# VectorE reads score maxima one tile ahead in the first feed-forward half, with at most two score groups per tile

## What was changed

The lists of score groups are laid out anew: no tile of `feed_1` has more than two uses ahead of it, 24 score groups stand in `feed_1` where there were 26, and attention steps 1 and 2 have two groups each. The first two uses each wait for the projection tile that held their own bank. In `feed_1` VectorE reads the maxima of tile j, then makes the halves and the layer norm part of tile j - 1, then the low half of a turned layer norm tile.

```diff
--- before.py
+++ after.py
@@ -63,12 +63,12 @@
     return [("S", g) for g in groups]
 
 
-FEED_AT = {0: S(0), 1: S(1, 2), 2: S(3, 4), 3: S(5), 4: [("G", 0)] + S(6), 5: S(7, 8), 6: S(9), 7: S(10, 11), 8: S(12),
-           9: S(13), 10: [("G", 1)] + S(14, 15), 11: S(16, 17), 12: S(18, 19, 20), 13: S(21), 14: S(22, 23, 24), 15: S(25)}
+FEED_AT = {0: S(0, 1), 1: S(2, 3), 2: S(4, 5), 3: S(6), 4: [("G", 0)] + S(7), 5: S(8, 9), 6: S(10), 7: S(11, 12), 8: S(13),
+           9: S(14), 10: [("G", 1)] + S(15), 11: S(16), 12: S(17, 18), 13: S(19), 14: S(20, 21), 15: S(22, 23)}
 FEED_USES = [u for j in sorted(FEED_AT) for u in FEED_AT[j]]
-STEP_USES = {s: S(25 + s) for s in range(1, 19)}
+STEP_USES = {s: S(25 + s) for s in range(3, 19)}
+STEP_USES.update({1: S(24, 25), 2: S(26, 27), 20: [("G", 3)]})
 STEP_USES[5].append(("G", 2))
-STEP_USES[20] = [("G", 3)]
 USES = FEED_USES + [u for s in sorted(STEP_USES) for u in STEP_USES[s]]
 NU = len(USES)
 assert sorted(USES) == sorted([("S", g) for g in range(NG)] + [("G", qt) for qt in range(TT)])
@@ -850,7 +850,8 @@
                 ps = score_ps[u % 2]
                 if u == 0:
                     pe.wait_ge(stacked, 16 * STACK_DMAS * (i + 1))
-                    pe.wait_ge(qkv_low, QKV * (i + 1))
+                if u < 2:
+                    pe.wait_ge(qkv_low, QKV * (i + 1) - 1 + u)
                 if NU * i + u >= 2:
                     pe.wait_ge(maxed, NU * i + u - 1)
                 if kind == "G":
@@ -1086,20 +1087,26 @@
                 dve.scalar_tensor_tensor(w_lo[:, m, k], qkvo_stage[:, m, k], gs[:, m, k:k + 1], w_hi[:, m, k],
                                          ALU.mult, ALU.subtract).then_inc(low_split, 1)
 
+            def hidden_parts(f, j, last_item):
+                dve.wait_ge(gelu_done, FJ * f + j + 1)
+                if j == 0 and not last_item:
+                    dve.wait_ge(stacked, 16 * STACK_DMAS * (f + 2))
+                dve.tensor_scalar(g_hi[:, j], probs[:, j % 2], scale[:, 4:5], None,
+                                  ALU.mult).then_inc(g_high, 1)
+                dve.wait_ge(g_high, FJ * f + j + 1)
+                dve.scalar_tensor_tensor(g_lo[:, j], probs[:, j % 2], scale[:, 4:5], g_hi[:, j],
+                                         ALU.mult, ALU.subtract).then_inc(g_low, 1)
+
             def feed_1(f, last_item=False):
-                for j in range(FJ):
-                    if not last_item:
-                        ahead(f + 1, j)
-                    dve.wait_ge(gelu_done, FJ * f + j + 1)
-                    if j == 0 and not last_item:
-                        dve.wait_ge(stacked, 16 * STACK_DMAS * (f + 2))
-                    dve.tensor_scalar(g_hi[:, j], probs[:, j % 2], scale[:, 4:5], None,
-                                      ALU.mult).then_inc(g_high, 1)
-                    dve.wait_ge(g_high, FJ * f + j + 1)
-                    dve.scalar_tensor_tensor(g_lo[:, j], probs[:, j % 2], scale[:, 4:5], g_hi[:, j],
-                                             ALU.mult, ALU.subtract).then_inc(g_low, 1)
-                    if not last_item:
-                        z_rows(f + 1, Z_STATS.get(j), Z_NORM.get(j))
+                for j in range(FJ + 1):
+                    if j < FJ and not last_item:
+                        reads(f + 1, j)
+                    if j > 0:
+                        hidden_parts(f, j - 1, last_item)
+                        if not last_item:
+                            z_rows(f + 1, Z_STATS.get(j - 1), Z_NORM.get(j - 1))
+                    if j < FJ and not last_item:
+                        z_low(f + 1, j)
 
             def z_rows(i, stats, normed):
 
@@ -1110,10 +1117,12 @@
                 if normed is not None:
                     norm(n + normed, 0, xn[:, normed % 2], xn[:, normed % 2], z_ready)
 
-            def ahead(i, j):
+            def reads(i, j):
 
                 for u in feed_uses(j):
                     score_read(i, u)
+
+            def z_low(i, j):
                 if j in Z_TURN:
                     low(i, ("z", Z_TURN[j]))
 
@@ -1217,7 +1226,8 @@
                     for j in range(QKV):
                         z_rows(i, Z_TAIL_STATS.get(j), Z_TAIL_NORM.get(j))
                     for j in range(FJ):
-                        ahead(i, j)
+                        reads(i, j)
+                        z_low(i, j)
                         z_rows(i, Z_STATS.get(j), Z_NORM.get(j))
                 u = len(FEED_USES)
                 for s in range(STEPS):
```

## The program it belongs to

```python
def block(x, gate_score, Wq, bq, Wk, bk, Wv, bv, Wo, bo, W1, b1, W2, b2, gamma1, beta1, gamma2, beta2):
    B, T, C = x.shape                                   # 16, 512, 512
    h = layernorm(x, gamma1, beta1)
    Q = (h @ Wq + bq).reshape(B, T, 16, 32).transpose(0, 2, 1, 3)
    K = (h @ Wk + bk).reshape(B, T, 16, 32).transpose(0, 2, 1, 3)
    V = (h @ Wv + bv).reshape(B, T, 16, 32).transpose(0, 2, 1, 3)
    scores = jnp.einsum('bhqd,bhkd->bhqk', Q, K) / np.sqrt(32)
    scores = jnp.where(causal, scores, -jnp.inf)
    attn = jax.nn.softmax(scores, axis=-1)
    ctx = jnp.einsum('bhqk,bhkd->bhqd', attn, V).transpose(0, 2, 1, 3).reshape(B, T, C)
    x1 = x + (ctx @ Wo + bo)
    h2 = layernorm(x1, gamma2, beta2)
    x2 = x1 + jax.nn.gelu(h2 @ W1 + b1, approximate=False) @ W2 + b2
    return x + gate_score[:, None, None] * (x2 - x)
```

## The kernel as it stood

| | before |
|---|---|
| time, median of 2 runs | 3004.34 us (3004.28 to 3004.4) |
| profiled execution, its own time | 2965.05 us |
| its span | 2963.3 us |
| TensorE (PE) busy | 2706.7 us, 91% |
| VectorE (DVE) busy | 1927.7 us, 65% |
| ScalarE (ACT) busy | 1408.0 us, 48% |
| GpSimd (POOL) busy | 646.3 us, 22% |
| chain that ended last | PE 76%, DVE 14%, ACT 4%, issue 3% |
| mean granted TensorE clock | 0.964 of full speed |

### Its profile

One profiled execution on the slowest core, in us unless ns is written; L12 is line 12 of the kernel. 1 busy time (PEld: TensorE's weight loads), 2 busy tenths in 40 slices (PEclk: granted clock), 3 DMA queues, 4 the chain that ended last, 5 costly groups with the idle time before them and its releaser, 6 DMA issues.

```text
span 2963.3 us, 50981 instructions
## 1 busy us (share of the span) xinstructions
PE 2706.7 (91%) x19518; PEld 1462.8 (49%) x19518; DVE 1927.7 (65%) x4272; ACT 1408.0 (48%) x2339; POOL 646.3 (22%) x1310
## 2 busy tenths in 40 slices
PE   7858898999989899998989989898998989899889
PEld 5534454544545454454545545454554545455444
DVE  3675766767676676767667675766767577576752
ACT  3373453735445273544627355462635536264451
POOL 1131130312213031221313122131312213131220
PEclk9659999999999999999999999999999999999999
DMA  4212020020201102020110202011020201102000
GB/s 128 72 58 51 15 59 21 23 61 19 65 16 49 31 23 61 19 61 19 44 36 23 61 19 61 12 47 40 16 69 19 61 12 36 48 19 65 8 22 15
DMA packets 141956, 117.62 MB, mean 40 GB/s; under 512 B 19345, under 2 KB 111505, under 8 KB 141201
## 3 DMA queue, kind: packets, MB, share of 16 engines
q1 hardware_dynamic: 136032, 112.77, 14.0%
q10 hardware_dynamic: 5680, 1.60, 0.3%
HBM read 46.69 MB, written 16.78 MB: 21 GB/s over the span
## 4 chain that ended last, share of the span: by engine, by line
PE 76%; DVE 14%; ACT 4%; issue 3%; POOL 1%; ACTq 1%; SPq 0%; DMA 0%; POOLq 0%; DVEq 0%
PE dense L807 19%; PE dense L821 17%; PE score L768 16%; PE dense L834 4%; PE trans L719 4%; DVE score L1134 3%; PE value L893 3%; ACT probs L575 2%; PE score L865 2%; DVE g_all L1099 2%; DVE pt_lo L1024 2%; PE trans L700 2%; DVE g_all L1096 2%; PE trans L834 1%; PE trans L807 1%
## 5 line engine op out<-in xcount | busy, mean ns | idle before, releaser
L585 ACT ACTIVATE probs<-trans,small 128x512 f32<-128x512 f32 (+1 forms) x704 | 518.1, 738 | 347.9 <-PE trans L719 296.1
L821 PE MATMUL dense<-w_hi,g_all 128*128 128x512 f16 x2048 | 648.8, 379 | 2.5 <-DVE out_sb L1166 2.5
L1024 DVE TENSOR_TENSOR pt_lo<-probs,pt_hi 128x512 f16<-128x512 f32 (+1 forms) x704 | 488.6, 696 | 245.5 <-PE value L895 196.0
L473 POOL TENSOR_SCALAR_AFFINE_SELECT probs<-probs 128x128 f32<-128x128 f32 (+2 forms) x704 | 295.9, 421 | 1202.6 <-ACT probs L585 1201.3
L575 ACT ACTIVATE probs<-dense,b,small 128x512 f32<-128x512 f32 x240 | 186.5, 777 | 685.9 <-PE dense L807 685.9
L538 ACT ACTIVATE pt_hi<-probs 128x512 f16<-128x512 f32 (+1 forms) x704 | 408.9, 581 | 17.1 <-POOL probs L473 9.2
L821 PE MATMUL dense<-w_lo,g_all 128*128 128x512 f16 x1024 | 387.8, 379 | 0.0
L807 PE MATMUL dense<-h_hi,w_hi 128*128 128x512 f16 x960 | 374.6, 390 | 1.4 <-DVE h_lo L1011 1.4
L807 PE MATMUL dense<-h_lo,w_hi 128*128 128x512 f16 x960 | 373.6, 389 | 0.0
L807 PE MATMUL dense<-h_hi,w_lo 128*128 128x512 f16 x960 | 373.5, 389 | 0.0
L1096 DVE TENSOR_SCALAR g_all<-probs,scale 128x512 f16<-128x512 f32 x256 | 124.6, 487 | 344.5 <-ACT probs L575 344.5
(11 more groups left out here) (192 smaller groups left out, 4343.9 us busy)
## 6 DMA issues: line engine op xcount, KB each, us to landing
stacks<-g_all SPq DMA_DIRECT2D x384, 128.0 KB, 2.4
xn<-in_x SPq DMA_DIRECT2D x64, 256.0 KB, 2.6
out<-out_sb SPq DMA_DIRECT2D x64, 256.0 KB, 2.1
base<-in_x SPq DMA_DIRECT2D x60, 256.0 KB, 2.8
g_all<-in_L_cond_W SPq DMA_DIRECT2D x4, 2048.0 KB, 8.5
stacks<-max_rows SPq DMA_DIRECT2D x128, 4.0 KB, 1.7
base<-in_x ACTq DMA_DIRECT2D x2, 512.0 KB, 5.3
stacks<-in_L_cond_Wq SPq DMA_DIRECT2D x1, 1024.0 KB, 8.1
```

The source lines that it names most:

```text
L473: pool.affine_select(out=own, in_=own, compare_op=ALU.is_ge, fill=0.0, base=0, pattern=[[0, heads], [1, P]], channel_multiplier=-1).then_i ...
L585: act.activation(probs[:, g % 3, 0:width], trans_ps[g % 2][:, 0:width], ACT.Exp, bias=log_p, scale=exp_scale).then_inc(exp_done, 1)
L821: mm = pe.matmul(ff_ps[:], gsrc[:, j, t * P:(t + 1) * P], wsrc[:, j], start=(n == 0), stop=(n == F_MMS - 1))
L1024: dve.tensor_tensor(pt_lo[:, g % 2, 0:width], probs[:, g % 3, 0:width], pt_hi[:, g % 3, 0:width], ALU.subtract).then_inc(p_low, 1)
```

## Timing with the edit

The kernel now needs 6.1% less time.

The changed kernel takes 2801.2 us (median of 11 runs, 2799.79 to 2801.91). The ratio is 0.9392, with a 95% interval of 0.9349 to 0.9435. The forecast was 2916 us with a range of 2880 to 2965, so the direction held and the gain came out more than twice as large: 203 us from the 3004.34 us that it started from, where it had 88; from the median of the ten runs it is 185 us, from the lower level 164.

A forecast was written before the change was run, and what follows sets the result against it. The prediction took TensorE to set the pace in the first feed-forward half, stopping three times an item. Its terms, 118 + 15 - 30 - 12, gave a gain near 90 us and a forecast of 2916 us, range 2880 to 2965.

The forecast's parts named there:

- first term: First feed-forward half: TensorE's waits for a score bank, 77.6 and 42.0 us, go almost completely, about 118 us.
- the step that failed: First feed-forward half: the slow tile after a stop may recover 1 us an item, 15 us together.
- the prediction's own sum: Whole kernel: 118 + 15 - 30 - 12, a gain near 90 us.
- The moved groups: First attention steps: group 28's product needs group 26's bank and starts near 1214.9; charged 2 us an item, 30 us.
- The late normalized rows: Normalized rows come later by one or two reads; three turns an item may wait a few tenths each, 12 us.
- The path to a slower kernel: Early attention steps each wait for a half and a read, 10 us an item: about 3035 us; slower by over 2% 0.04.

## Afterwards

### Why the gain was forecast in the right place and at less than half its size

The main cause is shown: in the kernel before, three tiles of each feed-forward half had a third score group ahead of them, whose bank VectorE freed only behind the GELU and both halves of the tile before, so TensorE stopped for some 2.5 us each time; and in executions near 3004 us its clock fell to half behind each stop (granted 0.51 of full speed behind one, 1.00 with the stops filled). With the stops kept but filled with throw-away matmuls, the kernel took 2936.6 us instead of 3004.3: 68 us are the clock. From there to the changed kernel's 2801.2 us are 135 us: the stops themselves and the small terms. Together that is the measured gain of 203 us from the 3004.34 us at which the forecast began; the forecast was 2916 us, a gain of 88.

**The stops.** The prediction's first term was that these waits for a bank would go almost completely, since VectorE frees the banks earlier and no tile has a third group. They did: none is left in the half. It gave them 118 us, read from the wait ahead of the released product. From the start of one tile's last matmul to the start of the next one's first the three gaps fell from 10.74 us (stops filled) to 1.72 us an item, 9.02 us, or 135 us in fifteen items. The wait row leaves out the third group's own product and the hand-over to the next tile, which lie in the same gap.

**The clock: the step that failed.** The prediction let the slow tile behind a stop "recover 1 us an item, 15 us together". It measured 68 us from the 3004 us level: 53 of the 112 us between the prediction's own sum, 91 us, and the 203. The other four misses, told in this section, are 7 to 17 us each, and each of them too made the forecast gain too small. The trace of before was of an execution of 2965.05 us, and the median beside it was 3004.34; the prediction took its terms from the one and subtracted them from the other, and the 39 us between them stood in no term. Another execution of the unchanged kernel, at 3004.29 us, has the same waits to the tenth, and all three tiles behind the stops slow (4.28, 4.07 and 3.95 us), where the trace of 2965 us has one in most items (3.87 us); an unhindered tile takes 2.59. Three such tiles are 4.5 us an item, again 68 us in fifteen items. From the 2965 us level the clock's share is about 29 us. The prediction had seen the slow tile, but counted one in each item, at less than the 1.28 us that it shows, and gave no cause for it.

The Trainium skill, "TensorE: Matmul & The Clock Gate", section "HAM oscillation — how this bites in real kernels", tells of a kernel in which TensorE waits ahead of every tile and each tile then starts at 1.2 GHz. The trace agrees: behind a stop in which TensorE was busy for 0.45 of 3.2 us, the granted clock was 0.51 of 2.4 GHz; with the stop filled it was 1.00. That is from the execution of 3004.29 us; in the one of 2965.05 us it holds for one of the three stops in most items.

**The moved groups.** Two score groups move from the half into the first attention steps. The prediction charged 30 us for it, 2 us an item, and had the product of group 28, which waits for the read of group 26, put back by about 1.6 us. Counted from the half's end it does come later, by 1.5 us, but the steps behind it make up part: with the two groups put back into the half, the rest of the item is 0.89 us shorter, 13 us in all, and the kernel 14 us faster.

**The late normalized rows.** VectorE makes the next item's normalized rows later by one or two reads, and the prediction charged 12 us for the turns that may wait for them; the gaps ahead of the three tiles concerned grew by 0.03, 0.12 and 0.18 us, 5 us in fifteen items.

**What the prediction left out.** Tiles 2 and 6, each behind a tile with two groups, also waited a little for a read: the gaps ahead of them fell by 0.49 and 0.48 us, the first in part because its products got smaller. The gap ahead of tile 7 fell by 0.18 us, as its second product is now one of a single head. That is 17 us in all. The split wait for the projection and the one group more that now runs ahead of the first tile stood in no term either; TensorE's wait for the projection fell from 25.7 to 14.5 us in all, and in the kernel with the two moved groups put back, which keeps both, the rest of the item is within 0.1 us of the kernel before, so the two nearly cancel. The sum closes: 135 + 68 + 17 - 13 - 5 is 202 us, and 203 were measured.

**Which part of the change does it.** Most of the gain comes with either. With the new order on VectorE alone the kernel took 2824.0 us, with the new lists alone 2835.4 us, both with the old wait for the projection; in both the granted clock stays full through the fifteen halves. A stop needed a third group and a late read together, so the gains of the parts do not add up.

**The path to a slower kernel.** The prediction's strongest one was that the two late reads would keep VectorE behind through the early attention steps, at 10 us an item. What the moved groups cost there was 0.89 us an item.

### What to carry to other kernels

Where one buffer's release stands behind other work on the releasing engine, either the order of that work or the number of buffers asked for ahead of it can take most of the wait away; test each alone before keeping both. The Trainium skill, "Perfetto Trace Analysis", section "Optimization Strategy", says that a gap that repeats on the engine that should be full can mean too few buffers; here such a gap, a wait of 2.4 to 2.8 us at the same three tiles of every item, fell to 0.1 to 0.6 us by the order of the reads alone, with the same two banks. And a profile is one execution: where its own time is not the median, first find what parts them, since a term read at one level can be more than twice as large at the other (the clock here: 29 and 68 us).

### What the runs showed of the hardware

A stop of TensorE can cost more than its length. Behind a stop of some 2.5 us in which it was nearly idle, the next 12 matmuls could take 3.9 to 4.3 us where they take 2.59 at full clock. Not every such stop had this cost: the same program meets a different number of such tiles from one execution to another, in most items one near 2965 us and three near 3004 us, with the same waits for banks (77.6 and 42.0 us in both). What sets an execution on one level or the other no run here shows. Ten useless matmuls in each stop brought all four runs to 2931 to 2937 us. The Trainium skill, "TensorE: Matmul & The Clock Gate", section "What's actually happening", says that the count of slow matmuls at a kernel's start varies from run to run of one kernel. Here the count of slow tiles behind the stops varies in the same way, and it is worth 39 us of 3004.
